# Expert tiles: first product computed transposed from copied weights, and rows signalled by token tile

### Which function is being tuned?

```python
def _L0_ffn_ref(x_bsD, router_DE, ...):
    x_aD = x_bsD.reshape(-1, d)
    scores_aE = x_aD @ router_DE
    topv_aK, topi_aK = jax.lax.top_k(scores_aE, TOP_K)            # TOP_K = 2 of E = 8
    ...
    gates_Ea = jax.nn.sigmoid(masked_aE).T
    routed_in_EaD = x_aD[None, :, :] * gates_Ea[:, :, None]
    mid_EaF = jnp.einsum('ead,edf->eaf', routed_in_EaD, w_in_eDF)      # F = 256
    sw_EaF = jnp.einsum('ead,edf->eaf', routed_in_EaD, w_swiglu_eDF)
    h_EaF = jax.nn.silu(mid_EaF) * sw_EaF
    out_EaD = jnp.einsum('eaf,efd->ead', h_EaF, w_out_eFD)
    shared_aF = jax.nn.silu(x_aD @ w_in_shared_FD.T) * (x_aD @ w_swiglu_FD.T)
    out_aD = shared_aF @ w_out_shared_DF.T + jnp.sum(out_EaD, axis=0)
...
x = x + _L0_attn_a_ref(_layernorm(x), ...)
x = x + _L0_ffn_ref(_layernorm(x), ...)
x = x + _L0_attn_b_ref(_layernorm(x), ...)
x = x + _L0_ffn_ref(_layernorm(x), ...)
```

### Which lines change?

In the expert loop the first product has its operands exchanged: the expert's weights are the stationary operand, in four pieces of 128x128, and the transposed input moves. Its result lies in PSUM with the hidden dimension on partitions, so the two transposes of the hidden values and the copy that followed them are gone, and the second product reads the hidden values directly. The stationary weights come from a ring of four 128x512 buffers: ScalarE copies the gate half and VectorE the up half of the tile's expert, two slots ahead, each with a register of its own for the expert. The second product follows the first by two slots instead of three and uses two PSUM banks instead of one. Apart from that, ScalarE signals gated rows after every token tile instead of after a whole group, and GpSimd waits for the tile that it scatters next.

```diff
...
@@ -441,7 +441,6 @@
                 for k in range(2):
                     last = nc.scalar.activation(rows_of[f][b][:, k, t, 0:D], plain_of[f][b][:, t, :], ACT.Copy,
                                                 scale=gts[:, k, i:i + 1])
-            if len(GROUPS[f][q]) * TT - 1 in tiles:
                 last.then_inc(S["rows_gated"], 1)
 
         def route_counted_act(act, f, q, small):
@@ -454,11 +453,12 @@
 
             if 0 in pairs:
                 pool.wait_ge(S["routed"], sum(len(GROUPS[e]) for e in range(f)) + q + 1)
-                pool.wait_ge(S["rows_gated"], sum(len(GROUPS[e]) for e in range(f)) + q + 1)
                 pool.wait_ge(zeroed[f], 16)
             for i in pairs:
                 t, k = i // 2 + GROUPS[f][q][0] * TT, i % 2
                 c = k * NT + t
+                if k == 0:
+                    pool.wait_ge(S["rows_gated"], f * NT + t + 1)
                 nc.gpsimd.indirect_dma_start(xg[f][:, :], bass.IndirectOffsetOnAxis(slots[:, c:c + 1], 0),
                                              rows_of[f][t // TT][:, k, t % TT, :], None)\
                     .then_inc(S["scattered"], 16)
@@ -1010,11 +1010,11 @@
         xT = room2(NB * P).rearrange("p (n c) -> p n c", n=NB)
         act_in = room2(NB * FF).rearrange("p (n c) -> p n c", n=NB)
         hid = room2(NB * FF).rearrange("p (n c) -> p n c", n=NB)
-        hT = room2(NB * FF).rearrange("p (n c) -> p n c", n=NB)
+        wst = room[:, 0:NB * 2 * FF].rearrange("p (n c) -> p n c", n=NB)
         s_act = room2(2 * T).rearrange("p (n c) -> p n c", n=2)
         s_hid = room2(2 * 2 * T).rearrange("p (n c t) -> p n c t", n=2, c=2)
         ys = room2(NB * D).rearrange("p (n c) -> p n c", n=NB)
-        MID, XTB, HTB, OUTB = bank[0:4], (bank[4], bank[7]), bank[5], bank[6]
+        MID, XTB, OUTB = bank[0:4], (bank[4], bank[7]), (bank[5], bank[6])
         PAIRS, SOUT = ((bank[1], bank[2]), (bank[5], bank[6])), bank[0]
 
         def shared_mid_pe(pe, f, b, c):
@@ -1138,7 +1138,7 @@
         def results_pool(pool, f):
 
             for j in range(NS):
-                pool.wait_ge(S["y_copied"], f * NS + j + 2)
+                pool.wait_ge(S["y_copied"], f * NS + j + 3)
                 nc.gpsimd.indirect_dma_start(yg[f][:, :], bass.IndirectOffsetOnAxis(homes[:, j:j + 1], 0),
                                              ys[:, j % NB, :], None).then_inc(stored_y[j % NB], 16)
 
@@ -1167,6 +1167,10 @@
         def ago(i, k, d):
 
             return (i, k - d) if k >= d else (i - 1, k - d + NB)
+
+        def later(i, k, d):
+
+            return (i, k + d) if k + d < NB else (i + 1, k + d - NB)
 
         def units_sp(sp, f):
             base = f * NS
@@ -1208,24 +1212,21 @@
                 pe.wait_ge(S["u_copied"], base + i * NB + k + NB - 1)
                 te.transpose(XTB[k % 2][:, 0:P], xs[:, k, 0:D], ident).then_inc(S["u_turned"], 1)
 
-            def mid(i, k, w):
+            def mid(i, k):
+                pe.wait_ge(S["w_gate"], base + i * NB + k + 1)
+                pe.wait_ge(S["w_up"], base + i * NB + k + 1)
                 pe.wait_ge(S["u_copied"], base + i * NB + k + 1 + NB)
                 pe.wait_ge(S["hidden"], base + i * NB + k + 1)
-                te.matmul(MID[k][:, :], xT[:, k, :], wff[:, w, :], start=True, stop=True)\
-                    .then_inc(S["mids"], 1)
-
-            def turn_h(i, k):
+                for c in range(2 * FF // P):
+                    last = te.matmul(MID[k][:, c * P:(c + 1) * P], wst[:, k, c * P:(c + 1) * P], xT[:, k, :],
+                                     start=True, stop=True)
+                last.then_inc(S["mids"], 1)
+
+            def down(i, k, w):
                 pe.wait_ge(S["hidden"], base + i * NB + k + 1 + NB)
-                pe.wait_ge(S["h_copied"], base + i * NB + k + 1)
-                for c in range(2):
-                    last = te.transpose(HTB[:, c * P:(c + 1) * P], hid[:, k, c * P:(c + 1) * P], ident)
-                last.then_inc(S["h_turned"], 1)
-
-            def down(i, k, w):
-                pe.wait_ge(S["h_copied"], base + i * NB + k + 2)
                 pe.wait_ge(S["y_copied"], base + i * NB + k + 1)
                 for c in range(2):
-                    last = te.matmul(OUTB[:, 0:D], hT[:, k, c * P:(c + 1) * P], wfo[:, w, c, :],
+                    last = te.matmul(OUTB[k % 2][:, 0:D], hid[:, k, c * P:(c + 1) * P], wfo[:, w, c, :],
                                      start=(c == 0), stop=(c == 1))
                 last.then_inc(S["downs"], 1)
 
@@ -1234,11 +1235,9 @@
                     turn_x(i, k + 1)
                 elif not final:
                     turn_x(i + 1, 0)
-                mid(i, k, whose[k])
+                mid(i, k)
                 if not first or k >= 2:
-                    turn_h(*ago(i, k, 2))
-                if not first or k >= 3:
-                    down(*ago(i, k, 3), whose[(k + 1) % NB])
+                    down(*ago(i, k, 2), whose[(k + 2) % NB])
                 if k < NB - 1:
                     load_expert(i, k + 1)
                 elif not final:
@@ -1247,9 +1246,6 @@
             load_expert(0, 0)
             turn_x(0, 0)
             unit_loop(pe, TURNS, slot)
-            turn_h(TURNS - 1, NB - 2)
-            down(TURNS - 1, NB - 3, whose[NB - 3])
-            turn_h(TURNS - 1, NB - 1)
             down(TURNS - 1, NB - 2, whose[NB - 2])
             down(TURNS - 1, NB - 1, whose[NB - 1])
             nc.disable_value_cache = False
@@ -1258,31 +1254,41 @@
             se = nc.scalar
             base = f * NS
             if f == 0:
-                act.sem_inc(S["h_copied"], 1)
-                act.sem_inc(S["y_copied"], 1)
-
-            def copy_h(i, k):
-                act.wait_ge(S["h_turned"], base + i * NB + k + 1)
-                se.activation(hT[:, k, :], HTB[:, 0:FF], ACT.Copy).then_inc(S["h_copied"], 1)
+                act.sem_inc(S["y_copied"], 2)
+
+            held = [act.alloc_register(f"gate{f}{k}") for k in range(NB)]
+            nc.disable_value_cache = True
+            act.wait_ge(S["mapped"], f + 1)
+            whose = [bass.RuntimeValue.of_register_unchecked(h, min_val=0, max_val=E - 1) for h in held]
+
+            def load_expert(i, k):
+                act.load(held[k], expert[0:1, bass.ds(i * NB + k, 1)])
+
+            def copy_gate(i, k):
+                se.activation(wst[:, k, 0:FF], wff[:, whose[k], 0:FF], ACT.Copy).then_inc(S["w_gate"], 1)
 
             def slot(i, k, first, final):
+                if k < NB - 2 or not final:
+                    copy_gate(*later(i, k, 2))
+                if k < NB - 3 or not final:
+                    load_expert(*later(i, k, 3))
                 act.wait_ge(S["mids"], base + i * NB + k + 1)
                 se.activation(act_in[:, k, :], MID[k][:, 0:FF], ACT.Silu).then_inc(S["silus"], 1)
                 if not first or k >= 2:
-                    copy_h(*ago(i, k, 2))
-                if not first or k >= 3:
-                    result(*ago(i, k, 3))
+                    result(*ago(i, k, 2))
 
             def result(i, k):
                 if not (f == 0 and isinstance(i, int) and i == 0):
                     act.wait_ge(stored_y[k], 16 * (f * TURNS + i))
                 act.wait_ge(S["downs"], base + i * NB + k + 1)
-                se.activation(ys[:, k, :], OUTB[:, 0:D], ACT.Copy).then_inc(S["y_copied"], 1)
-
+                se.activation(ys[:, k, :], OUTB[k % 2][:, 0:D], ACT.Copy).then_inc(S["y_copied"], 1)
+
+            for k in range(3):
+                load_expert(0, k)
+            for k in range(2):
+                copy_gate(0, k)
             unit_loop(act, TURNS, slot)
-            copy_h(TURNS - 1, NB - 2)
-            result(TURNS - 1, NB - 3)
-            copy_h(TURNS - 1, NB - 1)
+            nc.disable_value_cache = False
             result(TURNS - 1, NB - 2)
             result(TURNS - 1, NB - 1)
 
@@ -1303,7 +1309,22 @@
                 ve.tensor_tensor(hid[:, k, :], act_in[:, k, :], MID[k][:, FF:2 * FF], ALU.mult)\
                     .then_inc(S["hidden"], 1)
 
+            held = [dve.alloc_register(f"up{f}{k}") for k in range(NB)]
+            nc.disable_value_cache = True
+            dve.wait_ge(S["mapped"], f + 1)
+            whose = [bass.RuntimeValue.of_register_unchecked(h, min_val=0, max_val=E - 1) for h in held]
+
+            def load_expert(i, k):
+                dve.load(held[k], expert[0:1, bass.ds(i * NB + k, 1)])
+
+            def copy_up(i, k):
+                ve.tensor_copy(wst[:, k, FF:2 * FF], wff[:, whose[k], FF:2 * FF]).then_inc(S["w_up"], 1)
+
             def slot(i, k, first, final):
+                if k < NB - 2 or not final:
+                    copy_up(*later(i, k, 2))
+                if k < NB - 3 or not final:
+                    load_expert(*later(i, k, 3))
                 if k < NB - 1:
                     copy_x(i, k + 1)
                 elif not final:
@@ -1311,8 +1332,13 @@
                 if not first or k >= 1:
```

(7 more changed lines are left out.)

### What did one profiled run look like?

One profiled execution on the slowest core, in us unless ns is written; L12 is line 12 of the kernel. 1 busy time (PEld: TensorE's weight loads), 2 busy tenths in 40 slices (PEclk: granted clock), 3 DMA queues, 4 the chain that ended last, 5 costly groups with the idle time before them and its releaser, 6 DMA issues. The chain is left out here.

```text
span 741.0 us, 13041 instructions
## 1 busy us (share of the span) xinstructions
PE 566.8 (76%) x3476; PEld 327.1 (44%) x3477; DVE 426.3 (58%) x1257; ACT 279.0 (38%) x756; POOL 356.7 (48%) x563
## 2 busy tenths in 40 slices
PE   2666406999999889988859996368686877399990
PEld 2333102555555445445536664135453655156660
DVE  7888883667768668757523331466476544133332
ACT  1544512444445435343215553125344142044550
POOL 6355353666656766774525556012233237435551
PEclk9988756999999999999989999559988775799995
DMA  8999000000000000000122221300000001122216
GB/s 276 385 378 379 32 0 0 1 1 2 1 2 2 7 12 12 8 8 19 36 51 72 71 71 55 98 1 1 1 2 2 4 26 50 48 64 72 71 57 180
DMA packets 40356, 47.40 MB, mean 64 GB/s; under 512 B 4464, under 2 KB 27632, under 8 KB 40048
## 3 DMA queue, kind: packets, MB, share of 16 engines
q1 hardware_dynamic: 35696, 37.30, 15.7%
q0 software_dynamic: 4608, 9.48, 3.8%
HBM read 16.16 MB, written 30.60 MB: 63 GB/s over the span
## 5 line engine op out<-in xcount | busy, mean ns | idle before, releaser
L874 ACT ACTIVATE probs<-bank 128x512 f32<-128x512 f32 (+1 forms) x192 | 87.0, 528 | 134.8 <-PE bank L787 132.9
L1142 POOL DMA_INDIRECT results<-big,homes x80 | 76.7, 958 | 91.3 <-ACT big L1280 91.3
L798 PE MATMUL bank<-probs,big 128*64 128x256 f32 (+3 forms) x512 | 85.5, 456 | 12.5 <-POOL probs L906 12.5
L906 POOL TENSOR_SCALAR_AFFINE_SELECT probs<-probs 128x128 f32<-128x128 f32 (+1 forms) x192 | 61.0, 342 | 69.4 <-ACT probs L874 68.9
L1214 PE MATMUL bank<-wff,big 128*128 x160 | 92.0, 658 | 0.3
L1297 DVE COPY homes<-big 128x1 int32 (+1 forms) x80 | 12.3, 154 | 106.1 <-PE bank L1209 106.1
L911 POOL TENSOR_TENSOR first_two<-probs 128x384 f32<-128x384 f32 x64 | 64.3, 1005 | 18.0 <-issue 15.0
L1270 ACT ACTIVATE big<-bank 128x256 f32<-128x256 f32 x80 | 30.7, 384 | 96.0 <-PE bank L1214 96.0
L1492 POOL TENSOR_SCALAR_AFFINE_SELECT big<-big 128x512 f32<-128x512 f32 x32 | 20.1, 653 | 71.3 <-ACT big L1668 71.3
L488 PE MATMUL bank<-wv,xnT 128*128 128x512 f32 x64 | 36.8, 714 | 21.2 <-ACT big L562 21.2
L798 PEld LDWEIGHTS bank<-probs,big 128*64 128x64 f32 x512 | 31.7, 138 | 47.6 <-issue 25.2
(11 more groups left out here) (240 smaller groups left out, 1137.3 us busy)
## 6 DMA issues: line engine op xcount, KB each, us to landing
slot_rows<-blank SPq DMA_DIRECT2D x2, 9804.0 KB, 51.6
big<-slot_rows SPq DMA_DIRECT2D x80, 64.5 KB, 1.9
qks<-results SPq DMA_DIRECT2D x16, 256.0 KB, 4.9
wff<-in_ffn_in SPq DMA_DIRECT2D x1, 2304.0 KB, 12.1
results<-big,homes POOLq DMA_INDIRECT x80, 2.3
wfo<-in_ffn_out SPq DMA_DIRECT2D x1, 1152.0 KB, 12.0
x<-in_x_in SPq DMA_DIRECT2D x4, 256.0 KB, 3.7
out<-x SPq DMA_DIRECT2D x4, 256.0 KB, 2.8
```

What stands on the lines that cost most here:

```text
L798: te.matmul(OB[p][DV * i:DV * (i + 1), k * P:T], Vs[:, s, k, 2 * p + i, :], probs[:, 2 * p + i, BLK[k]:BLK[k] + T - k * P], start=(k == 0) ...
L874: se.activation(probs[:, g, 512 * c:512 * c + WIDTH[c]], SB[c][:, 0:WIDTH[c]], ACT.Exp).then_inc(S["expd"], 1)
L906: last = ge.affine_select(out=blk, in_=blk, compare_op=ALU.is_ge, fill=0.0, base=0, pattern=[[0, n], [1, P]] if n > 1 else [[1, P]], chann ...
L1142: nc.gpsimd.indirect_dma_start(yg[f][:, :], bass.IndirectOffsetOnAxis(homes[:, j:j + 1], 0), ys[:, j % NB, :], None).then_inc(stored_y[j % ...
```

### What were the times without the change?

| what | before |
|---|---|
| time, median of 3 runs (us) | 750.36 (745.96 to 751.17) |
| profiled execution: its time / its span (us) | 742.78 / 741.0 |
| busy over the span: TensorE / weight loads / VectorE / ScalarE / GpSimd (us) | 566.8 / 327.1 / 426.3 / 279.0 / 356.7 |
| mean granted TensorE clock, share of full speed | 0.879 |
| second loop, 645 to 723 us: TensorE / VectorE / ScalarE / GpSimd busy (us) | 75.73 / 27.35 / 37.21 / 36.34 |
| granted clock in that stretch | 0.96 |
| second mixture: slot numbers of eight token tiles written by VectorE | from 606.68, 0.17 us |

### What was predicted before the run?

The prediction took TensorE to set the pace in the expert loops, a slot falling from 1.80 to 1.50 us. Gains of 20 + 2 + 4 + 1 = 27 us, less 2 us, gave 725 us, range 713 to 744.

### Faster or slower?

New time over old: 0.9703, so faster.

| what | before | after |
|---|---|---|
| time, median of 4 runs (us) | 748.24 (745.96 to 751.17) | 725.24 (723.94 to 730.25) |
| ratio after / before | | 0.9703, 95% interval 0.965 to 0.9757 |
| profiled execution: span (us) | 741.0 | 728.5 |

The kernel became 3.0% faster, and 725.24 us is almost the 725 us that was forecast. The two profiled spans differ by 12.5 us only, against 23.0 us between the medians. Both kernels were therefore traced once more, and the stretches are compared on four traces.

A forecast was written before the change was run, and what follows sets the result against it.

The forecast's parts named there:

- The first product in 0.88 us instead of 0.96: Expert loops, TensorE: eight new instructions 0.11 us apart with weight loads hidden, so 0.88 us per slot instead of 0.96.
- The loops' term: Both expert loops: 0.25 us counted of the 0.30 us saved per slot, times 80 slots, 20 us.
- The removed transposes' 0.22 us: Expert loops, TensorE: the two transposes of the hidden values go, taking 0.22 us out of each slot.
- ScalarE and VectorE fit, but with little room: Expert loops: a 128x256 weight copy replaces one of 378 ns on ScalarE, VectorE gets one added; both seem to fit 1.5 us.
- register loads are an unpriced risk: Expert loops: ScalarE and VectorE each also load a register in every slot, which no profile row prices.
- the way to slower that the prediction named: Register loads and extra copies stretch a slot to 2.0 us, costing 16 us less 5: 761 us; chance of slower 0.09.
- The 2 us set aside for loop starts that wait for copies: Starts of the expert loops: 2 us taken off the forecast gain because they have copies to wait for.
- The shorter pipeline, 1 us at each loop's end: Ends of the two expert loops: the shorter pipeline takes about 1 us off each, 2 us in the sum.
- The signal by token tile, 4 us and 1 us: Scatters ahead of the loops start sooner: some 4 us gained in the second layer, 1 us in the first.

### Why the total was right, and which of its terms were not

The main cause of the gain is that a slot of the expert loops, the work of TensorE on one tile, became shorter: from one input transpose to the next it took 1.80 us before and 1.62 after, and 1.86 and 1.71 on average with the loop's branch. From the first transpose to the last result each loop took 79 us before and 71.5 to 72.3 after, about 15 us for the two. With the signal by token tile undone and the rest kept, the kernel was still 16.9 us faster than before. The other 5.6 us of the 22.4 (747.86 to 725.42 us on one chip) came from that signal.

**The first product in 0.88 us instead of 0.96: this step failed.** The pieces do follow 0.112 us apart with their weight loads hidden, but the product took 0.99 us, because the sequencer had four waits to work out ahead of it, two of them added by the change; its weight load starts 0.05 us after the last of these waits. With one wait in place of the four it took 0.89 us. So the slot fell by 0.18 us and not by 0.30, and with the loop's branch by 0.15 on average. The loops' term, forecast at 20 us for the slots, was about 11.5: from first to last transpose a loop took 71.1 us before and 65.4 after.

**The removed transposes' 0.22 us: half right.** Their array time went, and so did two waits. Against them stand the two new waits. One step did go: the first product's weights no longer need an address from a register, since they lie in the ring. By the count of steps alone a slot would have lost 0.1 us. What makes the remaining 0.05 us per slot (means over loop turns: 1.86 before, 1.71 after) was not separated. That the kernel before is held by its sequencer as well is shown by thinning its waits alone: 736.57 us, 10.7 less.

**ScalarE and VectorE fit, but with little room; register loads are an unpriced risk: too cautious.** They were idle for 0.59 and 0.74 us in a slot of 1.62. Each register load took 0.3 us of a sequencer that had time. With both copies made twice the kernel took 724.97 us, so the way to slower that the prediction named was far off. The 2 us set aside for loop starts that wait for copies were not lost either: last scatter to first transpose took 5 us before and after, and the loop's first product started 0.27 us after the second transpose in either kernel.

**The shorter pipeline, 1 us at each loop's end:** it was 1.9 us (from the last transpose to the last result 8.0 us before and 6.1 after, second loop).

**The signal by token tile, 4 us and 1 us: right.** The scatters of the eight tiles ahead of the second loop start 1.5 us after the first gated row instead of 5.5, and the second layer's stretch from first to last scatter fell from 49.5 to 46 us. Alone, this half made the kernel before 4.1 us faster; undone alone, it cost 5.6 us.

**Why the total came out.** The forecast sum was 25 us: 20 for the slots, 2 for the ends, 5 for the signal, less 2. Measured, the terms are about 11.5, 3.8, 5.6 and 0, or 21, and the medians say 22.4. A slot term that was too large by 8 us was partly covered by terms that were too small. Where the 1 to 2 us that remain lie is not shown: attention alone, which the change doesn't touch, took either 244 or 247 to 248 us in the traces of either kernel, and what chooses between the two was not found. That the forecast time of 725 us was met within 0.3 us is luck beyond that: it was counted down from 750.36 us, and four executions of the same kernel gave 748.24, so that a gain forecast 2 us too large met a start 2 us too high.

### What carries over to other kernels?

In a loop with run-time indices, count what the sequencer of the pacing engine has to do in one slot, not only what its array does: a wait that has long been satisfied still cost about 0.1 us of 1.6 here. Where one semaphore's order implies another's, wait for that one alone. Thinning the waits gave 13.7 us on top of the change, without touching a matrix instruction, and the version that has both, 711.69 us, is the fastest of all that ran. A test that tells the two bounds apart is cheap: add one instruction without a wait, then one wait without an instruction, and see which of them costs time.

### What did the runs show of the hardware?

A sequencer step shows as 37 ns in the trace, but the next one starts 95 ns later (0.463, 0.558, 0.653 and 0.748 us after 657); steps that work out an address lie up to 0.14 us ahead of the next one. The Trainium skill, "Perfetto Trace Analysis", Sequencer-only Instruction (DRAIN, etc), says why rows of this kind look short: the profiler reports the execution alone, while decoding, the wait for a semaphore and the push of its update lie outside the row. The traces agree, and the pitch, not the row, is what a step costs.

The conditional branch at the end of a turn took 0.21 us on TensorE's sequencer and stretched one slot in four by about 0.35 us in the changed kernel. With the sequencer ahead of the array it cost nothing: a turn of four slots took 5.80 us at 1.45 us a slot.

Eight float32 weight loads of 128x128, each with a matrix instruction of 128 columns, ran at 0.112 us a pair without a gap at a granted clock of 1.00, although each load's own row is 0.19 us long.
